# Transposes of normalized rows and attention weights moved from TensorE to the DMA queue, with most loads of x moved to GpSimd

### Which function is being tuned?

```python
def step_by_step(x, ...):                      # x: (64 images, 3, 128, 128)
    p = patches(x)                             # 64 images x 64 tokens x 768
    h = p @ tok_W.T + tok_b                    # embed, 256 wide
    n = layernorm(h)
    q, k, v = split(n @ W_qkv.T)               # 16 heads of 64
    dots = q @ k.T * 256 ** -0.5               # per image and head, 64 x 64 tokens
    dots = where(dots >= 6th largest of its row, dots, -max)
    h = h + (softmax(dots) @ relu(v)) @ W_out.T + b_out
    n = layernorm(h)
    for t in range(64):                        # over the images
        f, i = sigmoid(n[t] @ wf.T + c @ uf.T + bf), sigmoid(n[t] @ wi.T + c @ ui.T + bi)
        c = f * c + i * tanh(n[t] @ wc.T + c @ uc.T + bc)
    return h + tanh(n @ wo.T + c @ uo.T + bo)
```

### What does the change do?

`turn` and `turnp` leave TensorE. ScalarE and VectorE split the rows in SBUF into fp16 halves ahead of the transpose, into `z1_halves` (two pairs) and `pn_halves` (one pair, laid out so that the turned weights are block diagonal), and SP issues DMA transposes of 128x512 fp16: one for each pair's rows and one for each pair's weights, 64 in all. Their consumers wait for the DMA semaphores. The buffers `z1` and `z1_halves` have two places (`TB = 2`; `z1` had three). Loads 4 to 31 of x are issued by GpSimd after its own last split of the pair whose place is reused; x0 to x3 stay with SP. The lists of all engines are laid out anew: in `LOADS` the weights of the embedding come ahead of x1, and more embeds stand ahead of the first `values` and the first `recur`.

```diff
+TB = 2
-LOADS = ("x0 x1 tok0 tok1 tokb v0 x2 x3 v1 x4 x5 own0 q0 x6 own1 q1 own2 k0 k1 x7 out0 x8 own3 out1 ffn0 own4 x9 x10 "
...
+LOADS = ("x0 tok0 tok1 tokb x1 x2 v0 x3 own0 own1 v1 z0 q0 z1 q1 small own2 z2 own3 k0 own4 k1 out0 own5 own6 own7 "
+         "out1 ffn0 z3 own8 own9 own10 ffn1 p0 rec0 p1 rec1 own11 own12 z4 p2 own13 own14 p3 z5 p4 z6 p5 p6 own15 z7 "
...
     "pe": (
-        "embed:0:0 embed:0:1 embed:0:2 embed:1:0 embed:1:1 embed:1:2 embed:2:0 embed:2:1 embed:2:2 embed:3:0 turn:0 "
-        "embed:3:1 embed:3:2 values:0:0 values:0:1 embed:4:0 embed:4:1 embed:4:2 values:1:0 turn:1 values:1:1 embed:5:0 "
...
+        "embed:0:0 embed:0:1 embed:0:2 embed:1:0 embed:1:1 embed:1:2 embed:2:0 embed:2:1 embed:2:2 embed:3:0 embed:3:1 "
+        "embed:3:2 embed:4:0 embed:4:1 embed:4:2 embed:5:0 embed:5:1 embed:5:2 values:0:0 values:0:1 embed:6:0 embed:6:1 "
...
     "pool": (
...
+        "split:0:0 split:0:1 split:0:2 load:4 split:1:0 split:1:1 split:1:2 split:2:0 split:2:1 split:2:2 load:5 load:6 "
...
-        z1 = sb("z1", [P, PB, 2, DIM])
+        z1 = sb("z1", [P, TB, 2, DIM])
+        z1h = sb("z1_halves", [P, TB, 2, 2, DIM], F16)
+        z1hs = [z1h[:, :, :, n, :] for n in range(2)]
-        zt = halves("zt", [P, KD, ZB, P])
+        zt = sb("zt", [P, ZB, 2, KD, P], F16)
-        pd = halves("pd", [P, PB, 2, P])
+        pnh = sb("pn_halves", [P, PB, 2, 2, P], F16)
+        pd = sb("pd", [P, PB, 2, 2, P], F16)
...
+            def turn(b):                                   # SyncE
+                s = 2 * b % ZB
+                sp.wait_ge(turn_lo, b + 1)
+                if 2 * b + 2 > ZB:
+                    sp.wait_ge(score_done, 2 * b + 2 - ZB)
+                    for hf in range(2):
+                        sp.wait_ge(v_done[hf], 2 * b + 2 - ZB)
+                for n in range(2):
+                    sp.dma_start(zt[:, s + n, :, :, :].rearrange("p l k t -> p (l k) t"),
+                                 z1h[:, b % TB, n, :, :].rearrange("p l d -> p (l d)"), transpose=True
+                                 ).then_inc(turned[b % TB], 16)
+
+            def turn_weights(p):
+                sp.wait_ge(pt_lo, p + 1)
+                if p >= PB:
+                    sp.wait_ge(att_done, p - PB + 1)
+                sp.dma_start(pd[:, p % PB, :, :, :].rearrange("p l i c -> p (l i) c"),
+                             pnh[:, p % PB, :, :, :].rearrange("p l i c -> p (l i c)"), transpose=True
+                             ).then_inc(pt_done[p % PB], 16)
...
+            def patches(p):                                # GpSimd
+                pool.wait_ge(x_lo, SPLITS * (p - XB + 1))
+                pool.dma_start(xf[:, p % XB, :], x[p]).then_inc(ld_more[p % XB], 16)
...
-            def turn(b):                                   # TensorE
-                pe.wait_ge(z1_ok, 2 * b + 2)
-                take("turn", b)
-                for k in range(KD):
-                    for n in range(2):
-                        at = (2 * k + n) * P
-                        last = pe.transpose(p_turn[:, at:at + P], z1[:, b % PB, n, k * P:(k + 1) * P], ident[:])
-                last.then_inc(turn_done, 1)
-
             def values(p, hf):
-                pe.wait_ge(turn_lo, p // 2 + 1)
+                pe.wait_ge(*turned_through(p // 2))
...
-            def turnp(p):
-                pe.wait_ge(pn_ok, 2 * p + 2)
-                take("turnp", p)
-                pe.transpose(p_weights, pn[:, p % PB, :], ident[:]).then_inc(pt_done, 1)
-
             def attend(p):
 
-                pe.wait_ge(pt_lo, p + 1)
+                pe.wait_ge(*weights_turned(p))
...
             def turn(b):                                   # ScalarE
-                act.wait_ge(turn_done, b + 1)
-                act.activation(turned_place(zt[0], b), turned, ACT.Copy).then_inc(turn_hi, 1)
+                act.wait_ge(z1_ok, 2 * b + 2)
+                if b >= TB:
+                    act.wait_ge(*turned_through(b - TB))
+                act.activation(z1hs[0][:, b % TB, :, :], z1[:, b % TB, :, :], ACT.Copy).then_inc(turn_hi, 1)
...
             def turnp(p):                                  # VectorE
                 dve.wait_ge(pt_hi, p + 1)
-                for image in range(2):
-                    r = slice(64 * image, 64 * image + 64)
-                    last = dve.tensor_tensor(pd[1][r, p % PB, image, :], p_weights[r, :],
-                                             pd[0][r, p % PB, image, :], ALU.subtract)
-                last.then_inc(pt_lo, 1)
+                dve.tensor_tensor(weights_place(p, 1), pn[:, p % PB, :].rearrange("p (i c) -> p i c", i=2),
+                                  weights_place(p, 0), ALU.subtract).then_inc(pt_lo, 1)
```

More of the change, by code:

```diff
@@ L105 @@
     "pe": (
[43 rows of a table removed]
[39 rows of a table added]
+        "state_out"
     ),
     "act": (
[34 rows of a table removed]
[34 rows of a table added]
         "recur:58 recur:59 recur:60 recur:61 recur:62 recur:63"
@@ L273 @@
 SCHEDULE = {engine: steps_in(text) for engine, text in ORDER.items()}
-BANKS = {"turn": "t", "turn_own": "t", "turnp": "t", "lay": "t", "score": "a", "attend": "a", "query": "w", "fold": "w",
+BANKS = {"turn_own": "t", "lay": "t", "score": "a", "attend": "a", "query": "w", "fold": "w",
          "project": "w", "outx": "w", "state_out": "w"}
@@ L374, in build_program @@
         warm = sb("warm", [P, 1])
-        zt = halves("zt", [P, KD, ZB, P])
+        zt = sb("zt", [P, ZB, 2, KD, P], F16)
+        zts = [zt[:, :, n, :, :] for n in range(2)]
         qd = halves("qd", [P, HP, QROWS])
@@ L383, in build_program @@
         den, rden = sb("den", [P, PB, 2]), sb("rden", [P, PB, 2])
-        pd = halves("pd", [P, PB, 2, P])
+        pnh = sb("pn_halves", [P, PB, 2, 2, P], F16)
+        pd = sb("pd", [P, PB, 2, 2, P], F16)
+        pds = [pd[:, :, n, :, :] for n in range(2)]
         att_f = sb("att_f", [P, PB, HP, 2 * OWN])
@@ L396, in build_program @@
         pre = sb("pre", [P, GM * OWN])
-        state_rows = halves("state_rows", [P, KD, P])
+        state_rows = [xf[:, n, 0:KD * P // 2].bitcast(F16).rearrange("p (k t) -> p k t", k=KD) for n in range(2)]
         p_embed, p_turn, p_gates = banks("p_embed"), banks("p_turn"), banks("p_gates")
@@ L403, in build_program @@
         p_attn = banks("p_attn")
-        p_weights, p_z = p_turn[:, 0:P], p_turn[:, 0:DIM]
+        p_z = p_turn[:, 0:DIM]
         p_score, p_att = p_attn[:, 0:P], p_attn[:, 256:512]
@@ L415, in build_program @@
         ld_tokb, ld_small = sem("ld_tokb"), sem("ld_small")
-        ld_x = [sem(f"ld_x{n}") for n in range(XB)]
+        ld_x, ld_more = ([sem(f"{name}{n}") for n in range(XB)] for name in ("ld_x", "ld_more"))
         ld_own = [sem(f"ld_own{n}") for n in range(HB)]
@@ L424, in build_program @@
             sem(n) for n in ("embed_done", "h1_ok", "spread1_ok", "ln1", "eps1", "rstd1", "shift1_ok", "z1_ok"))
-        turn_done, turn_hi, turn_lo = sem("turn_done"), sem("turn_hi"), sem("turn_lo")
+        turn_hi, turn_lo = sem("turn_hi"), sem("turn_lo")
+        turned = [sem(f"turned{n}") for n in range(TB)]
         own_done, own_hi, own_lo = sem("own_done"), sem("own_hi"), sem("own_lo")
-        pt_done, pt_hi, pt_lo = sem("pt_done"), sem("pt_hi"), sem("pt_lo")
+        pt_hi, pt_lo = sem("pt_hi"), sem("pt_lo")
+        pt_done = [sem(f"pt_done{n}") for n in range(PB)]
         v_done, v_hi, v_lo = ([sem(f"{n}{h}") for h in range(2)] for n in ("v_done", "v_hi", "v_lo"))
@@ L445, in read_out @@
             kind, n = step[0], step[1] if len(step) > 1 else 0
-            return {"turn": (turn_lo, n + 1), "turn_own": (own_lo, n + 1), "turnp": (pt_lo, n + 1),
+            return {"turn_own": (own_lo, n + 1),
                     "score": (raw_ok, n + 1), "attend": (att_read, n + 1), "query": (query_lo, QUERIES * n + step[-1] + 1),
@@ L455, in own, with turned_through, weights_turned @@
             return slice(ROW_OF[r], ROW_OF[r] + ROWS[r])
+        def turned_through(b):
+            return turned[b % TB], 32 * (b // TB + 1)
+        def weights_turned(p):
+            return pt_done[p % PB], 16 * (p // PB + 1)
         block = ctx.enter_context(nc.Block())
@@ L461, in patches @@
             def patches(p):
-                if p >= XB:
-                    sp.wait_ge(x_hi, p - XB + 1)
-                    sp.wait_ge(x_lo, SPLITS * (p - XB + 1))
                 sp.dma_start(xf[:, p % XB, :], x[p]).then_inc(ld_x[p % XB], 16)
@@ L495, in _ @@
                     small()
+                elif load.startswith("z"):
+                    turn(int(load[1:]))
+                elif load.startswith("p"):
+                    turn_weights(int(load[1:]))
                 elif load.startswith("own"):
@@ L536, in scale @@
                 if p >= PB:
-                    pool.wait_ge(pt_done, p - PB + 1)
+                    pool.wait_ge(pt_lo, p - PB + 1)
                 for image in range(2):
@@ L567, in _ @@
             pool.wait_ge(power_ok, 1)
```

(64 more changed lines are left out.)

### What does the profiler show before the change?

The page is one execution under the profiler, slowest core; times in us unless marked ns, Lnnn a source line. Parts: engine busy times, 40 slices in busy tenths (PEclk is TensorE's granted clock), DMA queues, the critical chain, the costliest instruction groups (busy, mean ns, idle before and its releaser), DMA issues.

```text
span 352.0 us, 16756 instructions; the slowest of 8 cores (347.2 to 352.0 us)
## 1 busy us (share of the span) xinstructions
PE 308.4 (88%) x5980; PEld 239.3 (68%) x5980; DVE 252.9 (72%) x914; ACT 199.9 (57%) x520; POOL 147.3 (42%) x346
## 2 busy tenths in 40 slices
PE   0579996889999999999999899999999989998651
PEld 0356665567787876666887778996767867787551
DVE  3446989997788788977377888979877777654424
ACT  3446787868767556866455576647463665441101
POOL 3356449786456515452272674442231113202002
PEclk9998999999999999999999999999999998995555
DMA  7969507434000003040002121001000000000001
GB/s 176 303 195 287 190 4 229 141 94 135 10 7 7 6 11 132 4 139 2 3 7 96 26 75 52 6 7 48 7 3 5 3 6 4 3 4 4 3 3 61
DMA packets 8597, 21.93 MB, mean 62 GB/s; under 512 B 1474, under 2 KB 2626, under 8 KB 8516
## 3 DMA queue, kind: packets, MB, share of 16 engines
q1 hardware_dynamic: 8516, 20.86, 19.2%
HBM read 19.80 MB, written 0.52 MB: 58 GB/s over the span
## 4 chain that ended last, share of the span: by engine, by line
PE 58%; DVE 13%; issue 12%; ACT 6%; POOL 5%; DMA 2%; DVEq 1%; POOLq 0%; ACTq 0%; SPq 0%
PE p_v L581 6%; PE p_v L582 5%; PE p_v L583 5%; PE p_gates L763 5%; PE p_gates L780 4%; PE p_embed L581 3%; PE p_embed L583 3%; PE p_embed L582 3%; PE p_wide L655 3%; DMA stage<-in_tok_w 2%; PE p_attn L581 2%; PE p_attn L583 2%; PE p_wide L581 2%; PE p_wide L583 2%; PE p_wide L582 2%
## 5 line engine op out<-in xcount | busy, mean ns | idle before, releaser
L511 POOL TENSOR_TENSOR xs_lo<-xf,xs_hi 128x256 f16<-128x256 f32 x96 | 64.7, 697 | 47.8 <-ACT xs_hi L841 47.8
L581 PE MATMUL p_embed<-tokw_hi,xs_hi 128*128 128x256 f16 x168 | 46.6, 277 | 15.7 <-DVE tokw_lo L943 12.9
L858 ACT ACTIVATE vn_hi<-p_v 128x512 f16<-128x512 f32 x64 | 38.1, 595 | 28.8 <-PE p_v L583 28.3
L581 PE MATMUL p_v<-vw_hi,zt_hi 128*128 128x512 f16 x128 | 49.2, 385 | 1.5 <-DVE vn_lo L943 1.4
L943 DVE SCALAR_TENSOR_TENSOR vn_lo<-p_v,vn_hi 128x512 f16<-128x512 f32 x64 | 43.5, 684 | 9.7 <-ACT vn_hi L858 8.8
L582 PE MATMUL p_v<-vw_lo,zt_hi 128*128 128x512 f16 x128 | 49.2, 385 | 0.0
L583 PE MATMUL p_v<-vw_hi,zt_lo 128*128 128x512 f16 x128 | 48.9, 382 | 0.0
L583 PE MATMUL p_embed<-tokw_hi,xs_lo 128*128 128x256 f16 x168 | 46.6, 278 | 0.0
L582 PE MATMUL p_embed<-tokw_lo,xs_hi 128*128 128x256 f16 x168 | 46.6, 277 | 0.0
L763 PE MATMUL p_gates<-state_halves,recw_lo 128*128 128x8 f16 x768 | 34.6, 167 | 7.2 <-DVE state_halves L1100 7.0
L763 PEld LDWEIGHTS p_gates<-state_halves,recw_lo 128*128 128x128 f16 x768 | 31.8, 97 | 12.6 <-issue 10.3
(11 more groups left out here) (156 smaller groups left out, 1045.7 us busy)
## 6 DMA issues: line engine op xcount, KB each, us to landing
xf<-in_x SPq DMA_DIRECT2D x32, 384.0 KB, 4.1
stage<-in_v_w SPq DMA_DIRECT2D x2, 512.0 KB, 10.8
hown<-h SPq DMA_DIRECT2D x64, 8.0 KB
stage<-in_q_w SPq DMA_DIRECT2D x2, 512.0 KB, 4.5
stage<-in_k_w SPq DMA_DIRECT2D x2, 512.0 KB, 7.6
stage<-in_out_w SPq DMA_DIRECT2D x2, 512.0 KB, 9.5
stage<-in_ffn_w SPq DMA_DIRECT2D x2, 512.0 KB, 6.7
stage<-in_rec_w SPq DMA_DIRECT2D x2, 512.0 KB, 5.5
```

The lines of the kernel that those rows point to most:

```text
L511: pool.tensor_tensor(xs[1][:, p % XS, cut], xf[:, p % XB, cut], xs[0][:, p % XS, cut], ALU.subtract).then_inc(x_lo, 1)
L581: pe.matmul(o, sh, mh, start=start, stop=False, skip_group_check=skip)
L858: act.activation(vn[0][:, p % VB, 512 * hf:512 * hf + 512], p_v[hf][:, :], ACT.Relu).then_inc(v_hi[hf], 1)
```

### What were the times without the change?

| | before |
|---|---|
| median of 3 runs | 352.8 us (351.52 to 353.93) |
| profiled execution: its own time | 353.62 us |
| its span on the slowest core (core 0) | 352.0 us |
| spans of the eight cores | 347.2 to 352.0 us |
| TensorE matmuls busy | 308.4 us, 88% of the span |
| VectorE / ScalarE / GpSimd busy | 252.9 / 199.9 / 147.3 us |
| chain that ended last, by engine | PE 58%, DVE 13%, issue 12%, ACT 6%, POOL 5%, DMA 2% |

### What happened to the run time?

Run time went up by 4.3%.

The changed kernel took 368.7 us (median of 4 runs, 366.9 to 368.9) where the kernel before took 352.9 us: a ratio of 1.043, 95% interval 1.038 to 1.049, so 15.9 us slower. The forecast was 345 us.

The account below looks back on a forecast made before the run. The prediction took TensorE to bound the kernel where the change acts, through the middle. From 352.8 us it took 15 us of gains and added 7 us of losses, giving 345 us, range 334 to 372.

Parts of the forecast that it names:

- the cost of the ramp: Ramp: DMA 90% busy and GpSimd also issuing 28 loads; its loss lies within the 7 us taken off.
- 15 us were counted as gained: Whole kernel: 11.9 us of turns off TensorE, 2 us of waits, first embed 1.5 us earlier; together about 15 us.
- 7 us as lost: Whole kernel: 7 us off for transposes before `values` and `attend`, the more exposed ramp and the serial recurrence at the end.
- A transpose was priced by its landing, at 3 us: Before `values` and `attend`: a 128 KB transpose estimated at 3 us, plain store 1.8 us, mostly hidden by the new order.
- The rival named in the prediction: SP's queue: 64 transposes of 6 us keep it busy 384 us; kernel some 390 us. Slower by over 1%: 0.32.
- The issue of a load by GpSimd: Ramp: GpSimd issues 28 loads besides three splits of 0.70 us a pair; unmeasured cost put at 1 us each.
- The 11.9 us taken off TensorE: TensorE: 16 `turn` of 0.46 us and 32 `turnp` of 0.14 us removed, counting nearly in full in the middle.
- The earlier start: Start of the kernel: embedding weights ahead of x1 let the first embed start some 1.5 us earlier.
- The reading of the middle: Middle: TensorE bounds, busy 38.2 to 39.5 of every 40 us at full clock; VectorE, ScalarE and GpSimd have room.
- the condition that its inputs come in time: Middle: what leaves TensorE counts nearly in full only as long as TensorE's inputs come in time.

### Why was the prediction wrong?

The forecast was 345 us, and the kernel took 368.7 us against 352.9 us. The main cause is SP's queue, first of all in the ramp, the 125 us ahead of the first recurrence step. SP works through one fixed list, each DMA transpose holds it for 1.2 us and each copy of own rows for 0.65 us, and the rows of pairs 8 to 11 stand in that list behind attention weights, weight loads and own rows. Ready at 73 and 80 us, they were issued at 87 and 96 us, and TensorE stood still for 6.4 us in one piece until 104 us: the last two of these transposes landed only 6.4 and 7.0 us after their issue. Putting that one list in the order in which its entries become ready, with all transfers kept, brought the kernel from 4.3% slower than the one before to 0.3% (356.1 us). Leaving out the copies of own rows, 42 us of issue, did the same with the list unchanged (355.3 us).

- The step that failed was the cost of the ramp: 15 us were counted as gained and 7 us as lost, for everything that the change adds together with the end. With that gain, the loss would have had to be 31 us to give the measured time. On the one core compared (core 3 of each kernel), the first recurrence step alone came 22.9 us later, at 124.0 instead of 101.1 us. TensorE was idle 24.9 us between 20 and 130 us instead of 9.8, and its granted clock in that stretch was 0.92 instead of 1.00.
- A transpose was priced by its landing, at 3 us. In the median that was right, 3.5 us for rows and 3.1 for weights; the two that ended the longest wait took 6.4 and 7.0. Missing was what it costs the queue that issues it, 64 x 1.2 = 77 us beside 64 x 0.65 = 42 us for own rows, and that each entry waits for those ahead of it. The rival named in the prediction, transposes of 6 us each that keep the queue busy for 384 us with TensorE waiting in order behind them, had the right queue and the waiting in order, but five times the price. The queue was not full over the span; it was in the wrong order, and for 18 us (81 to 99 us) without a pause.
- The issue of a load by GpSimd was put at 1 us. It measured 0.65 us and 0.57 us of waiting for its own split, 1.2 in all. The size was right, and that it is mostly hidden was not: with this part alone, the kernel before took 366.9 us, some 12 us more. GpSimd's short layernorm and softmax steps lie between those of ScalarE and VectorE in the chain of each pair, and stand behind the load. TensorE was idle 7 us more between 20 and 130 us in that run, and the first step came 11 us later. In the changed kernel this cost overlaps with the queue's. With the list as it was, the loads back on SP gained 1.5%; with the list mended, 0.6%, with intervals that overlap.
- The 11.9 us taken off TensorE (11.84 by its own terms) left TensorE but did not become time. With transposes that cost nothing (no DMA, the halves written where the matmuls read) the kernel took 350.9 us, 0.8% faster than before. From the first step to the end that kernel needed 231.6 us on the same core (342.9 - 111.3) where the one before needed 246.1. Of these 14.5 us, some 7.9 are the turns, 9 of rows and 27 of weights, that stood behind the first step on TensorE (9 x 0.46 + 27 x 0.14), and 5.8 are three embeds, 54 matmuls of 0.108 us, which the new order puts ahead of it. Ahead of the first step, it lost 10.2 us: those embeds, 6 us more of TensorE idle, and a clock of 0.97.
- The earlier start was about right: the embedding weights ahead of x1 let VectorE take up the first embed at 12.8 instead of 14.6 us on that core, 1.8 us where 1.5 was forecast. The reading of the middle was right in part: between 130 and 300 us TensorE stayed the engine that bounds, busy 159.8 of 170 us, but the condition that its inputs come in time did not hold. It waited 5.4 us for turned rows behind the first step. With the queue's list mended those waits were gone, and of the 15.0 us that this core gained by it 7.6 lay behind the first step.

Open: the new order of TensorE was not run with the transposes left on TensorE, so how much of the ramp's loss it brings on its own, apart from the 5.8 us of embeds, is worked out and not shown. The slow landing at the longest wait fell together with two loads of x issued by GpSimd, and whether they caused it is open. Nor was the fall of the clock separated from the idle time ahead of it.

The Trainium skill, in "DMA: Bandwidth & Descriptors" under "Rules for kernel authors", says of spreading DMAs over several issuing engines that it brings no bandwidth and "only saves sequencer issue time". The runs agree as to the issue time: moving the loads of x to GpSimd took 0.4 us of issue for each from SP and gave 1.2 us for each to an engine with work in the chain, and by itself that made the kernel before 3.3% slower.

### What carries over to other kernels?

Price a DMA three times: until it lands, for the engine that issues it, and for what stands behind it in that engine's list. A queue that carries loads now and results in the chain later must be put in the order in which its entries become ready; where a change moves work into it, look at the moment at which each entry was ready and at which it was issued. In this kernel, work taken off the busiest engine in the steady middle was worth little, because what replaced it lengthened the ramp ahead of a serial recurrence.

### What was not expected of the hardware?

A DMA transpose of 128x512 fp16 within SBUF holds SP for 1.2 us (1.17 to 1.24 in most, up to 2.5), where a 512 KB load holds it for 0.5 us in most. It lands 3.1 to 3.5 us after its issue in the median; the two that ended the longest wait took 6.4 and 7.0 us. A plain load issued by GpSimd holds GpSimd for 0.6 us (0.55 to 0.79) and in most cases waited 0.57 us for the engine's own last instruction to be done. Behind an idle stretch of TensorE of 6.4 us the granted clock was 0.50 from 104 to 108 us and 0.88 in the 4 us behind.
